# Attention scores placed among TensorE's phases by a list schedule instead of a fixed pace

**Profiler page.** The page is one execution under the profiler, slowest core; times in us unless marked ns, Lnnn a source line. Parts: engine busy times, 40 slices in busy tenths (PEclk is TensorE's granted clock), DMA queues, the critical chain, the costliest instruction groups (busy, mean ns, idle before and its releaser), DMA issues. The chain is left out here.

```text
span 3817.9 us, 122938 instructions
## 1 busy us (share of the span) xinstructions
PE 3611.7 (95%) x51200; PEld 2270.9 (59%) x51200; DVE 2769.0 (73%) x5593; ACT 1655.8 (43%) x3138; POOL 846.5 (22%) x1486
## 2 busy tenths in 40 slices
PE   7999999999999999989999999999999999999998
PEld 4555555555555555556666666666666666666666
DVE  4444444444444443279999999999999999999996
ACT  3222222222222222136666655665565555655655
POOL 1333333333333333311111111111111111111110
PEclk9999999999999999989999999999999999999999
DMA  3111100111011000232222222223222223222221
GB/s 104 34 33 33 33 32 29 33 33 33 27 33 33 27 25 28 64 94 66 68 67 69 69 69 80 77 77 91 65 80 75 78 74 90 62 79 80 80 77 39
DMA packets 111304, 223.33 MB, mean 58 GB/s; under 512 B 8160, under 2 KB 85472, under 8 KB 102624
## 3 DMA queue, kind: packets, MB, share of 16 engines
q1 hardware_dynamic: 110816, 216.19, 19.3%
HBM read 165.70 MB, written 50.47 MB: 57 GB/s over the span
## 5 line engine op out<-in xcount | busy, mean ns | idle before, releaser
L807 ACT ACTIVATE probs<-ps_attn 128x512 f32<-128x512 f32 x2176 | 1182.1, 595 | 808.1 <-PE ps_attn L955 806.0
L973 PE MATMUL ps_attn<-probs,vx 128*32 128x128 f32 x17408 | 831.6, 277 | 15.3 <-issue 11.1
L955 PE MATMUL ps_attn<-ident,rows 64*128 64x64 f32 x17408 | 785.5, 230 | 29.0 <-issue 14.7
L878 DVE TENSOR_SCALAR rows<-rows,row_max 128x1664 f32<-128x1664 f32 (+15 forms) x1024 | 801.3, 783 | 0.0
L955 PEld LDWEIGHTS ps_attn<-ident,rows 64*128 64x128 f32 x17408 | 639.9, 139 | 257.0 <-issue 138.9
L800 POOL TENSOR_SCALAR_AFFINE_SELECT rows<-rows 128x128 f32<-128x128 f32 x1024 | 302.2, 295 | 1809.3 <-DVE rows L878 1809.3
L441 DVE TENSOR_TENSOR act<-ps,silu_w 128x512 f32<-128x512 f32 x256 | 175.2, 689 | 641.2 <-POOL silu_w L238 641.2
L973 PEld LDWEIGHTS ps_attn<-probs,vx 128*32 128x32 f32 x17408 | 460.1, 110 | 226.2 <-issue 21.6
L238 POOL TENSOR_TENSOR silu_w<-silu,weightT 128x512 f32<-128x512 f32 x256 | 339.2, 1325 | 1066.1 <-ACT silu L312 1065.3
L869 DVE CUSTOM_DVE_ANT_0 rows<-ps_attn,early 128x640 f32<-128x640 f32 (+7 forms) x512 | 452.0, 883 | 29.4 <-PE ps_attn L932 29.1
L869 DVE CUSTOM_DVE_ANT_0 rows<-ps_attn,factor 128x640 f32<-128x640 f32 (+7 forms) x512 | 452.2, 883 | 16.7 <-PE ps_attn L932 16.4
(11 more groups left out here) (105 smaller groups left out, 2952.6 us busy)
## 6 DMA issues: line engine op xcount, KB each, us to landing
early<-table SPq DMA_DIRECT2D x32, 1024.0 KB, 19.3
factor<-table SPq DMA_DIRECT2D x32, 1024.0 KB, 19.1
q_parts<-early SPq DMA_DIRECT2D x96, 128.0 KB
k_parts<-early SPq DMA_DIRECT2D x96, 128.0 KB
early<-q_parts SPq DMA_DIRECT2D x32, 384.0 KB
early<-k_parts SPq DMA_DIRECT2D x64, 192.0 KB
qx<-q_parts SPq DMA_DIRECT2D x32, 384.0 KB
kx<-k_parts SPq DMA_DIRECT2D x64, 192.0 KB
```

The lines of the kernel that those rows point to most:

```text
L807: nc.scalar.activation(dst, src, func, scale=scale).then_inc(t_read, 1)
L878: nc.vector.tensor_scalar(row, row, 0.0, top[:, s % NTOP:s % NTOP + 1], ALU.max, ALU.subtract).then_inc(row_done, 1)
L955: last[h] = nc.tensor.transpose(bank_of("half", (j, h))[:, at:at + HALF], rows[q][own, r, k * P:(k + 1) * P], ident[own, own])
L973: last = mm(ps[a * QW:(a + 1) * QW, ACC, q * P:(q + 1) * P].rearrange("p (h c) -> p h c", h=2), vx[u % 2][:, k, :], probs_of(c, a), start= ...
```

**Old kernel.**

- median of 3 runs: 3822.94 us (3821.85 to 3824.82)
- profiled execution: 3819.74 us, span 3817.9 us
- granted TensorE clock, mean: 0.991
- busy over the span: TensorE 3611.7 us, VectorE 2769.0, ScalarE 1655.8, GpSimd 846.5

**Task.**

```python
xn = layernorm(x)
R_hat = (1 + exp(v)) / (1 + exp(v - w * abs(i - j)))
scores = relu(q @ k.T) * R_hat          # [b, h, 2048, 2048]
scores = where(j > i, -inf, scores)
attn = softmax(scores / sqrt(16), axis=-1)
ctx = attn @ val
out = x + (ctx @ Wo + bo) + ffn(xn)     # ffn: 8 experts, 2 for each token
```

**Patch.** A row of over 1,024 columns is cut into 1,024 and the rest, no longer into two near halves. The fixed pace is replaced by a list schedule: the program runs a small model of TensorE, VectorE and ScalarE with the constants below, in ns, and places a slot in front of a transposed pair or an output when the model finds its buffer free in time. The points at which VectorE normalises and adds follow from the same placement.

```diff
-SLOT_WORK = 75
-SECOND_WORK = 126
+PAIR, SWITCH, OUTPUT, SCORE_PIECE, FOLD_TIME, PROJECT_TIME = 496, 93, 218, 216, 630, 1930
+SCORES_LAND, SCALED_SEEN, PAIR_LAND, DIAGONAL = 220, 90, 256, 450
+SCALE_TIME, SCALE_COLUMN, LESS_TIME, LESS_COLUMN, NORMALISE_TIME, ADD_TIME = 78, 1.04, 131, 0.52, 502, 751
+EXP_FIRST, EXP_NEXT, COPY_TIME = 598, 494, 390
...
-                        first = (t + 2) // 2 * P if (t + 1) * P > SLOT else (t + 1) * P
-                        slots += [(len(tiles), 0, first)] + [(len(tiles), first, (t + 1) * P - first)] * (first <= t * P)
+                        slots += [(len(tiles), k, min(SLOT, (t + 1) * P - k)) for k in range(0, (t + 1) * P, SLOT)]
...
-        LEAD = 0.68 * pace[-1] / NU
...
-            while made < NS and (pace[made] <= progress * pace[-1] / NC + LEAD or c == NC - 1) and (made < 2 or row_free(made - 2) <= c):
+        def vector_until(s):
+            nonlocal dve_at
+            while len(scaled_at) <= s and len(scaled_at) < made and row_free(len(scaled_at)) // 2 in pair_at:
+                x = len(scaled_at)
+                n, k0, kn = slots[x]
+                dve_at = max(dve_at + extra.pop(x, 0), scores_at[x] + SCORES_LAND, pair_at[row_free(x) // 2]) + SCALE_TIME + SCALE_COLUMN * kn
+                scaled_at.append(dve_at)
+                if x and ends_tile(x - 1):
+                    last, l0, ln = slots[x - 1]
+                    dve_at += LESS_TIME + LESS_COLUMN * (l0 + ln)
+                    row_at[last] = dve_at
+            return len(scaled_at) > s
+
+        def place(point, c, ready, later):
+            nonlocal made, pe_at
+            while made < NS and (made < 2 or row_free(made - 2) <= c) and (made < 2 or vector_until(made - 2)):
+                pieces = -(-slots[made][2] // G)
+                free = scaled_at[made - 2] + SCALED_SEEN if made >= 2 else 0
+                start, postponed = max(pe_at, free), max(pe_at + later, free)
+                needed = dve_at if made == 0 or vector_until(made - 1) else never
+                if start > max(pe_at, ready) and (start >= postponed or postponed + pieces * SCORE_PIECE + SCORES_LAND <= needed):
+                    break
+                placed.setdefault(point, []).append(made)
+                pe_at = start + pieces * SCORE_PIECE
+                scores_at.append(pe_at)
                 made += 1
...
+        for c in range(1, NC, 2):
+            j = c // 2
...
+                rows_at = max(row_at.get(n, never) + DIAGONAL * diagonal for n, diagonal in rows_of_pair[j])
+                ready = max(rows_at, exp_at.get((j - 2, 1), 0), exp_at.get((j - 1, 0), 0))
+                was = made
+                place(("pair", j), c - 2, ready, SWITCH + PAIR + SWITCH)
...
             for k in batch_after.get(c, ()):
+                ready = exp_at[k // 2, 1] + SCALED_SEEN
+                place(("output", k), c, ready, OUTPUT)
+                pe_at = max(pe_at, ready) + OUTPUT
...
-            for s in slots_first:
-                scores(s)
             for c in range(NC):
                 if c % 2:
+                    for s in placed.get(("pair", c // 2), ()):
+                        scores(s)
                     transposed(c // 2)
                 for k in batch_after.get(c, ()):
-                    for s in slots_between[k]:
+                    for s in placed.get(("output", k), ()):
                         scores(s)
                     output(k)
```

More of the change, by code:

```diff
@@ L645, in attention @@
         ends_tile = lambda s: s + 1 == NS or slots[s + 1][0] != slots[s][0]
[L646 to L649, removed]
         def row_free(s):
@@ L677, in attention @@
                     proj_after.setdefault(boundary(c + 19 + 8 * half), []).append((b, g, half))
[L679 to L682, removed]
-            while made < NS and (pace[made] <= progress * pace[-1] / NC + LEAD or c == NC - 1) and (made < 2 or row_free(made - 2) <= c):
-                made += 1
-            return range(first, made)
-        slots_first, slots_between = next_slots(-1, 0), {}
-        outputs = 0
@@ L688, in attention @@
-        for c in range(NC):
-            for k in batch_after.get(c, ()):
-                slots_between[k] = next_slots(c, outputs)
-                outputs += 1
+        rows_of_pair = {}
+        for j in range(NC // 2):
+            rows_of_pair[j] = {(tile_at[u, q, QUAD - 1], blocks[-1][2] >= QUAD * q) for u, half, blocks in chunks[2 * j:2 * j + 2] for q, r, k in blocks}
+        never = float("inf")
+        made, made_at, placed = 0, {}, {}
+        pe_at = dve_at = act_at = 0.0
+        scores_at, scaled_at, row_at, pair_at, exp_at, extra = [], [], {}, {}, {}, {}
@@ new lines, in attention @@
+        pair_at[-1] = 0.0
+        for c in range(1, NC, 2):
+            j = c // 2
+            while True:
+                if made == NS:
+                    vector_until(NS - 1)
+                    row_at.setdefault(slots[-1][0], dve_at + LESS_TIME + LESS_COLUMN * SLOT)
+                else:
+                    vector_until(made - 1)
+                rows_at = max(row_at.get(n, never) + DIAGONAL * diagonal for n, diagonal in rows_of_pair[j])
+                ready = max(rows_at, exp_at.get((j - 2, 1), 0), exp_at.get((j - 1, 0), 0))
+                was = made
+                place(("pair", j), c - 2, ready, SWITCH + PAIR + SWITCH)
+                if ready < never and made == was:
+                    break
+                assert made > was or ready < never
+            pe_at = max(pe_at + SWITCH, ready) + PAIR
+            pair_at[j] = pe_at
+            act_at = max(act_at, pe_at + PAIR_LAND) + EXP_FIRST
+            exp_at[j, 0], exp_at[j, 1] = act_at, act_at + EXP_NEXT
+            act_at += EXP_NEXT + COPY_TIME * (c in evac_after) + 2 * COPY_TIME * (c in fold_after)
+            pe_at += SWITCH
+            for k in batch_after.get(c, ()):
+                ready = exp_at[k // 2, 1] + SCALED_SEEN
+                place(("output", k), c, ready, OUTPUT)
+                pe_at = max(pe_at, ready) + OUTPUT
+            for kinds, time in ((fold_after, FOLD_TIME), (ctx_after, FOLD_TIME), (proj_after, PROJECT_TIME)):
+                pe_at += time * len(kinds.get(c, ()))
+            if c in fold_after:
+                extra[made + 2] = extra.get(made + 2, 0) + NORMALISE_TIME
+            if c in proj_after:
+                extra[made] = extra.get(made, 0) + ADD_TIME
```

**Outcome.** New time over old: 1.0514, so slower.

The changed kernel took 4,019.1 us (4,018.0 to 4,023.16) against 3,823.05 us (3,821.85 to 3,824.82) before it: a ratio of 1.0514, 95% interval 1.0496 to 1.0533, or 196 us more. The profiled execution has a span of 4,016.4 us at a mean granted clock of 0.954, where it was 0.991.

The account below looks back on a forecast made before the run. The prediction took VectorE to bound the attention stage, tied to TensorE through two score buffers. From 3,823 us it took 28 us of waits and 4 us at the end, added 2 for the cut: 3,793 us, range 3,770 to 3,822.

Parts of the forecast that it names:

- VectorE sets the pace, and its idle time is what an order can return: Attention stage: VectorE is busy 393.59 and 391.64 of 400 us; its 46.6 us of score waits caps the gain.
- Some 60% of 46.6 us, 28 us, would go: Attention stage: score slots also in front of transposes halve the stretch between places, saving 28 us of VectorE's score waits.
- A greedy order follows the rows more closely, which cuts 4 us at the end: After VectorE's last row, where TensorE runs about 38 us more: transposes closer behind the rows may cut about 4 us.
- The cut adds 2 us at most: Long rows on VectorE: 1,792 columns take 2,231 ns as 1,024 and 768, formerly 2,211; plus 2 us at most.
- The strongest way to be slower: the model drifts, and doubled waits give 3,870 us: TensorE's fixed order stands at unfree banks or unready pairs, doubling VectorE's 46.6 us waits: about 3,870 us; slower 0.15.

**Why the prediction was wrong.**

The main cause: the list schedule puts blocks of 16 to 18 score slots (a slot is up to 1,024 columns of a row's scores) in front of 13 pairs whose rows are ready long before TensorE comes to transpose them. With the planner made to place one slot at a time where it does not yet know a row's time, the kernel took 3,901.0 us in place of 4,019.1, so the blocks cost 118 of the 196 us. Letting, besides, the slots run ahead as far as before (16.4 of a unit's slots placed when TensorE comes to its first pair, not 8.6) gave 3,842.7 us: the thin lead cost another 58. The two hang together, since a block arises where the lead has fallen to 8 slots: with the list schedule kept and the old cut of rows put back, where the lead stays at 9 or more, the kernel took 3,858.4 us. The thicker lead alone was not run. The remaining 18 us were not taken apart; the new cut of rows under the old pace took about 8 (3,831.2 against 3,823.2 us).

- **VectorE sets the pace, and its idle time is what an order can return.** It did set it before the change, and its work hardly changed (2,769.0 to 2,777.3 us busy). But idle time can grow as well as shrink: its waits for scores and for free rows went from 46.6 to 209.6 us. TensorE was the thing to weigh: with 368 to 372 of 400 us of work it had 7 to 8% to spare. A block of 23 us in which it makes scores alone leaves it behind, and VectorE, having filled every free row, waits about 10.6 us ((93.4 + 43.8) / 13), 13 times: after 12 of these blocks and after the 26 slots at the stage's start.
- **Some 60% of 46.6 us, 28 us, would go.** This is the step that failed. It took from the diff that more places must mean a better order, without reading what the planner does when a row's time is not known. There `ready` is infinite, the test that ends the placing can't hold, and slots go in until the buffers end it: in one such block the pair's last row was masked at 2,790.52 us and its transposes began at 2,808.79, 18.3 us later. In place of 28 us less, VectorE's waits grew by 163 us.
- **A greedy order follows the rows more closely, which cuts 4 us at the end.** It does follow them more closely, and that was a loss. The old pace kept 16 slots ahead at each unit's start; the new order lets the number fall 16, 13, 9, 8, and 8 is both where the blocks start and where TensorE has nothing ready. With one slot placed at a time, so the blocks gone and the lead still at 8, TensorE stood 1.90 us at one unit's start and VectorE waited 104.6 us for scores; with the lead restored as well it waited 58.7 us. The 4 us at the end failed too: from VectorE's last row to the end it took 50.3 us in place of 39.3, as the last block stands in front of the last unit's first pair. With one slot placed at a time it took 36.2 us, so without the blocks the order can bring some 3 us there.
- **The cut adds 2 us at most.** With the cut alone the kernel took some 8 us more, ratio 1.0024 (1.0013 to 1.0035). VectorE's durations were right (1,218 and 1,012 ns), but it was busy 4.4 us longer in all (2,773.4 against 2,769.0 us). Its waits for scores did not grow (35.9 us, 46.6 before), so they are not the rest of the 8 us, which was not taken apart.
- **The strongest way to be slower: the model drifts, and doubled waits give 3,870 us.** The direction and the two engines were right, the cause and size were not. The plan itself holds the long gaps in front of the 13 pairs, 19.8 to 22.9 us for a measured 20.7 to 24.6. Durations do differ: in the kernel with the lead restored it is 1.52 us in the median from pair to pair where no slot lies between, 1.35 in the plan. But that kernel has the same constants as the changed one and loses only 18 us.
- **The clock, which the prediction left out.** In the blocks it fell to 0.50, the lower of its two levels (1.2 of 2.4 GHz), in one of them after TensorE had waited 1.55 and 1.20 us with 0.56 us of work between, and the attention stage had 364 us at that level in place of 65. That looks like the cause, but with extra multiplications in the blocks, which brought full clock there and left 140 us at half clock, the kernel still took 4,007.1 us. The Trainium skill says of this in "TensorE: Matmul & The Clock Gate", section "What's actually happening", that the clock goes by how busy the engine has been and that activity lifts the throttle. The trace agrees: with the extra multiplications the clock in a block rose from 0.57 to 1.00, without them it stayed at 0.50. In the blocks half clock slows an engine that waits much of the time anyhow (busy 11.11 of 20 us in one).

That a ready pair can't pass the slots ahead of it shows in the trace by these 18.3 us, in which TensorE worked off the block's scores first. The Trainium skill states in "PSUM — Partial Sum Buffer", section "Engine vs sequencer instructions", that matrix multiplications start and complete in program order; the trace agrees.

**What to carry to other kernels.**

When a program plans an engine's order, print the plan before it is trusted: the longest run of one kind of work and the lead at each boundary showed in a list what cost 118 and 58 us here. A planner's "not known yet" must not act as "never": place the one step that makes the time known, then ask again. And where two engines have under 10% to spare each, a greedy order that eats the lead needs a floor for it, as the fixed pace had.

**What was not expected of the hardware.**

Two short waits of TensorE close together can bring a short stretch at half clock right behind them: in the kernel that places one slot at a time, waits of 1.90 and 0.85 us with 0.56 us of work between were followed by windows at 0.66 and 0.50, where the transposes of two pairs took 0.91 and 0.96 us in place of 0.71. Busy us by engine in windows of 2 us, with the clock third from the end:

```profile
2790.00:2792.00 2.00, 0.56 (x8) 0.20 (x8) 2.00 (x5) 0.00 (x0) 0.07 (x1) 1.00 0.14 53
2792.00:2794.00 2.00, 1.70 (x32) 1.30 (x36) 1.71 (x8) 0.70 (x2) 0.88 (x3) 0.66 0.15 53
2794.00:2796.00 2.00, 2.00 (x32) 1.09 (x26) 1.22 (x4) 0.77 (x2) 0.29 (x1) 0.50 0.13 53
```

From 1,640 us on that run had 201 us at half clock, the one with the lead restored as well 111 and the kernel before 65, so part of what a thin lead costs may be paid through the clock; no run here takes the two apart. One wait by itself need not bring it: in the kernel before, TensorE did next to nothing for 2 us, and the clock stayed at 1.00 there and behind:

```profile
2512.00:2514.00 2.00, 0.03 (x2) 0.03 (x2) 2.00 (x5) 0.00 (x0) 0.00 (x0) 1.00 0.53 180
2514.00:2516.00 2.00, 2.00 (x48) 1.48 (x52) 1.06 (x2) 1.09 (x2) 0.30 (x1) 1.00 0.19 72
```
